# Layer products in two lanes of 64 rows and attention tiles in threes, in a transformer tower of three stages

## The chip, the cores and the metric

One Trainium2 chip, one core. The metric is the device time of one execution in microseconds. The runs of the kernel before took 6822.12, 6826.29 and 6925.46 us, median 6826.29 us.

## What is computed

Everything is float32. Eight sequences of 1024 tokens of 192 features are cut to the 717 tokens with the highest score; the kernel calls their order a sort. Then four layers of attention and a feed-forward part, 12 heads of 16, and at the end a layer of eight experts with routing. The attention layer, cut to what matters:

```python
for i in range(L):                                   # L = 4
    q, k, v, c = (heads(x @ W[i] + b[i]) for W, b in ((Wq, bq), (Wk, bk), (Wv, bv), (Wc, bc)))
    cn = jnp.linalg.norm(c, axis=-1, keepdims=True)
    s1 = 1.0 - jnp.einsum('bhld,bhrd->bhlr', c, c) / (cn * jnp.swapaxes(cn, -1, -2)) + eye
    s2 = jnp.einsum('bhld,bhrd->bhlr', q, k) * scale
    p = 0.5 * jax.nn.softmax(s1, axis=-1) + 0.5 * jax.nn.softmax(s2, axis=-1)
    ctx = jnp.einsum('bhlr,bhrd->bhld', p, v).transpose(0, 2, 1, 3).reshape(B, S, D)
    attn_out = layer_norm(ctx @ Wo[i] + bo[i] + x, g1[i], b1[i])
    h = jax.nn.gelu(attn_out @ Wi[i] + bi[i], approximate=False)      # 192 -> 768
    x = layer_norm(h @ Wo2[i] + bo2[i] + attn_out, g2[i], b2[i])
```

## The kernel before, in words

Three parts run one after the other: the choice of tokens, the layers (`layers`, from line 389), the experts. The change is in the layers alone. A layer of one sequence is a step, so there are 32 steps (STEPS). A sequence is 720 tokens, 6 tiles (T) of 120 (P), two halves (HALF) of 360.

A step walks through 72 attention tiles (STEP_TILES). A tile is 120 keys by 360 queries by 4 heads of one kind: tiles 0 to 35 are those of the cosine scores (the stacks c and d), 36 to 71 those of the dot products (k and q). For each tile TensorE makes the scores of two pairs of heads (`scores`, line 669; each pair in two lanes of 64 rows of the array, 48 or 50 of them used), ScalarE turns each pair into exponentials (line 871), and TensorE multiplies those by the values (`values`, line 690; the 4 heads beside each other in 4 column groups of 32; each product of plain float32 runs as two passes). Each pair of heads has two banks of PSUM of its own, so the scores of a pair wait for ScalarE to have read the tile before. In each tile stand also two products whose row maxima are those of the dot products to come (`maxima`, line 714; VectorE reduces them, line 993).

Everything else is a "job": a product or a transpose into one of three banks of a ring (BANKS, line 375). `take` (line 633) waits until VectorE has freed the bank of the job three before; VectorE takes the jobs in the same order. The jobs of a step are: tail jobs of the step before (`tail_jobs`, line 764: context turned, output projection, norm, turned again, hidden products `mlp_in`, output products `mlp_out`), jobs of the step after (`projection_jobs`, line 784: input turned, Q, K, C and V, C turned), turned sums of the values (`turn_out`) and turned maxima (`turn_max`). `settled` (line 649) waits for all banks to be free, ahead of a product that reads what VectorE has just copied.

Which job stands at which tile is written by hand in tables (lines 328 to 346): `HIDDEN_AT`, for one, has a hidden product of one half of the tokens at tiles 13, 15, ... 35. The tiles go in pairs (line 824): scores and maxima of the first tile, the values of the two tiles before, scores and maxima of the second, then the jobs of both. VectorE, ScalarE and GpSimd follow the same tables. A Q, K, hidden, C/V or output product has its 192 rows in two chunks of 96 (MT, DM), one after the other, so four passes into one bank.

ScalarE's Gelu of the hidden features stands at tile 37 (GELU_AT), that of the whole step in one instruction (line 864). SP issues the DMAs: the split operands of Q, K and C go to DRAM and come back as stacks (`load_stack`, line 541), and the input of a step is loaded two steps ahead, behind the C and V products (line 595).

The terms used below: a first tile is one with values behind its scores, a bare tile one without a job. A bundle is, in the changed kernel, a pair of jobs made together; a trio is three tiles.

## Time and profile before

| what | value |
|---|---|
| median of 3 runs | 6826.29 us (6822.12 to 6925.46) |
| the profiled execution | 6865.85 us, of it span 6864.1 us |
| mean granted clock of TensorE | 0.947 of full speed |
| TensorE busy | 6116.5 us, 89% |
| VectorE busy | 4604.3 us, 67% |
| ScalarE busy | 3536.8 us, 52% |
| GpSimd busy | 1527.9 us, 22% |

Spans and durations below come from that one execution. Its span is what lies between the first and the last instruction; the rest of its time, 1.75 us, lies around it. TensorE's products are pipelined, and the profile's ends for them are modelled, so a busy TensorE isn't one at its peak: the distance from one start to the next tells more than the duration. In a row of the time line, the number behind the x counts instructions that were merged, and the brackets say how long the engine was idle ahead of them and for whom.

### The profile page before, as it was taken

The page shows a single profiled execution, that of the slowest core. Times are in us where ns is not written, and L with a number is a line of the kernel's source. Part 1 is how long each engine was busy: PE and PEld are TensorE (multiplying, and loading weights), DVE is VectorE, ACT ScalarE, POOL GpSimd, SP SyncE. Part 2 cuts the span into 40 slices and gives each one's busy share as a digit, 9 for nine tenths or more (in the row PEclk, how much of TensorE's full clock was granted, in tenths as well). Part 3 has the DMA queues.
Part 4 walks back from the last instruction along what each step waited for, and adds up shares of the span by engine and source line. Part 5 has one row for each costly group of instructions (what it writes and reads, how often), then busy time and mean ns, then how long its engine had stood idle before and what let it go on. Part 6 is the DMA issues. An engine that isn't in the chain of part 4 may idle for free. (4 is left out here: it accounts for less than half of the span.)

```text
span 6864.1 us, 111808 instructions
## 1 busy us (share of the span) xinstructions
PE 6116.5 (89%) x43101; PEld 3279.9 (48%) x43101; DVE 4604.3 (67%) x10951; ACT 3536.8 (52%) x4744; POOL 1527.9 (22%) x647
## 2 busy tenths in 40 slices
PE   0489999999989999999989999999989999998698
PEld 0245454444445554444444445444444545544456
DVE  7667666667767666666666677666766766776344
ACT  0156555555555555555555565555555665556210
POOL 3222222122222222212222222212222222221100
PEclk9899999999999999999999999999999999999777
DMA  3533222333333322333333322233333331232111
GB/s 116 115 66 69 54 50 59 63 66 74 63 74 69 69 49 46 68 67 66 63 74 69 69 53 54 55 67 66 69 74 63 69 65 45 56 62 47 28 39 32
DMA packets 205104, 432.48 MB, mean 63 GB/s; under 512 B 54077, under 2 KB 74757, under 8 KB 204469
## 3 DMA queue, kind: packets, MB, share of 16 engines
q1 hardware_dynamic: 201525, 419.29, 29.3%
q8 instruction: 334, 5.47, 0.4%
q0 software_dynamic: 3072, 6.30, 0.3%
q14 instruction: 173, 1.42, 0.1%
HBM read 284.18 MB, written 139.02 MB: 62 GB/s over the span
## 5 line engine op out<-in xcount | busy, mean ns | idle before, releaser
L871 ACT ACTIVATE la_prob<-la_score 120x720 f32<-120x720 f32 x4608 | 3288.1, 770 | 2665.8 <-PE la_score L631 2657.8
L993 DVE TENSOR_REDUCE la_neg_max<-la_job 120x1 f32<-120x360 f32 (+1 forms) x4608 | 2208.2, 523 | 773.9 <-PE la_job L631 765.8
L631 PE MATMUL la_out<-la_prob,la_v_aug 120*32 120x360 f32 (+1 forms) x18432 | 1702.4, 488 | 0.6 <-ACT la_prob L871 0.6
L631 PE MATMUL la_job<-la_k_stack,la_q_stack 48*120 48x360 f32 x4608 | 946.8, 346 | 82.9 <-DVE la_neg_max L993 52.6
L631 PE MATMUL la_score<-la_q_stack,la_k_stack 50*120 50x360 f32 x4608 | 937.4, 391 | 87.0 <-ACT la_prob L871 64.5
L631 PE MATMUL la_score<-la_c_stack,la_d_stack 48*120 48x360 f32 x4608 | 953.9, 393 | 42.0 <-ACT la_prob L871 36.6
L631 PEld LDWEIGHTS la_out<-la_prob,la_v_aug 120*32 120x32 f32 (+1 forms) x18432 | 491.5, 111 | 684.3 <-issue 576.6
L631 PEld LDWEIGHTS la_score<-la_c_stack,la_d_stack 48*120 48x120 f32 x4608 | 454.0, 185 | 694.2 <-ACT la_prob L871 429.9
L631 PEld LDWEIGHTS la_score<-la_q_stack,la_k_stack 50*120 50x120 f32 x4608 | 435.6, 180 | 642.0 <-ACT la_prob L871 545.4
L1190 POOL TENSOR_TENSOR la_part<-la_opT,la_part 96x1440 fp32r<-96x1440 f32 x96 | 313.2, 3263 | 1578.6 <-DVE la_part L923 1578.6
L631 PEld LDWEIGHTS la_job<-la_k_stack,la_q_stack 48*120 48x120 f32 x4608 | 535.0, 186 | 189.9 <-DVE la_neg_max L993 103.8
L631 PE MATMUL la_job<-la_featT,la_wi 96*128 96x360 f32 x1536 | 568.7, 495 | 36.9 <-DVE la_featT L898 36.9
L1203 POOL TENSOR_TENSOR la_c_norm<-la_c_norm,la_minus_half 120x72 f32<-120x72 f32 x32 | 380.4, 11889 | 527.8 <-DVE la_c_norm L910 527.8
L631 PE MATMUL la_job<-la_wo,la_hid 128*120 128x192 f32 x2304 | 425.2, 335 | 4.5 <-ACT la_hid L875 4.5
L631 PEld LDWEIGHTS la_job<-la_wo,la_hid 128*120 128x120 f32 x2304 | 368.8, 184 | 48.1 <-issue 29.6
L631 PEld LDWEIGHTS la_job<-la_featT,la_wi 96*128 96x128 f32 x1536 | 279.9, 194 | 219.3 <-DVE la_featT L898 44.7
L934 DVE COPY la_o_sb<-la_out 128x360 f32<-128x360 f32 x384 | 204.4, 532 | 258.8 <-PE la_out L631 258.8
L1017 DVE TENSOR_SCALAR la_hid<-la_job,la_bi_col 128x360 f32<-128x360 f32 x384 | 226.3, 589 | 186.5 <-PE la_job L631 180.5
L964 DVE TENSOR_TENSOR la_x<-la_job,la_resid 120x192 f32<-120x192 f32 (+1 forms) x288 | 121.3, 421 | 331.4 <-PE la_job L631 279.0
L1198 POOL TENSOR_TENSOR la_opT<-la_c_tok 120x1152 f32<-120x1152 f32 x32 | 67.4, 2108 | 944.3 <-DVE la_c_tok L903 944.3
L631 PE MATMUL la_job<-la_wcv,la_xT 96*120 96x384 f32 x768 | 257.8, 493 | 0.0
L645 PE MATMUL la_job<-la_ident,la_x_in 120*96 120x120 f32 x384 | 64.0, 294 | 214.2 <-DMA la_x_in<-state_scratch 187.7
(167 smaller groups left out, 5463.6 us busy)
## 6 DMA issues: line engine op xcount, KB each, us to landing
parts_scratch<-la_part SPq DMA_DIRECT2D x192, 540.0 KB, 5.3
la_q_stack<-parts_scratch SPq DMA_DIRECT2D x576, 90.0 KB, 3.2
la_k_stack<-parts_scratch SPq DMA_DIRECT2D x576, 90.0 KB, 4.0
la_c_stack<-parts_scratch SPq DMA_DIRECT2D x576, 90.0 KB, 4.9
la_d_stack<-parts_scratch SPq DMA_DIRECT2D x576, 90.0 KB, 5.8
la_x_in<-state_scratch SPq DMA_DIRECT2D x32, 540.0 KB, 4.5
la_resid<-state_scratch SPq DMA_DIRECT2D x32, 540.0 KB, 9.4
state_scratch<-la_x SPq DMA_DIRECT2D x32, 540.0 KB, 10.4
```

Of the source, the lines that this page charges most:

```text
L631: return nc.tensor.matmul(out, a, b, start=start, stop=stop)
L645: last = nc.tensor.transpose(job_ps[0:DM, bank, t * P:(t + 1) * P], src[:, half * 3 + t, m * DM:(m + 1) * DM], ident[0:P, 0:P])
L871: nc.scalar.activation(prob[:, at % 3, 2 * pair:2 * pair + 2, :], score_ps[0:P, 2 * pair:2 * pair + 2, 0:HALF], ACT.Exp, scale=-1.0 if at ...
L934: nc.vector.tensor_copy(o_sb[:], out_ps[:, 0:HALF]).then_inc(o_copied, 1)
L964: nc.vector.tensor_tensor(x1[:, rows, :], job_ps[0:P, bank, 0:len(tiles) * D].rearrange("p (t d) -> p t d", d=D), resid[:, rows, :], ALU.a ...
L993: nc.vector.tensor_reduce(neg_max[:, g, half, at:at + 1], keys, AX.XY, ALU.max, negate=True).then_inc(bank_free, 1)
L1017: nc.vector.tensor_scalar(hid[:, m, half * HALF:(half + 1) * HALF], job_ps[:, bank, 0:HALF], bi_col[:, m:m + 1], None, ALU.add).then_inc(b ...
L1190: nc.gpsimd.tensor_tensor(part[1][:, :, :], opT_view, part[0][:, :, :].bitcast(F32), ALU.subtract).then_inc(low_ready, 1)
L1198: nc.gpsimd.tensor_tensor(squares_view, c_flat, c_flat, ALU.mult).then_inc(squared, 1)
L1203: after(nc.gpsimd.tensor_tensor(c_norm[:], c_norm[:], minus_half[:], ALU.pow))
```

## The change

- Products of 192 rows are cut into three chunks of 64 (DC) instead of two of 96. The features are held twice over in height: rows 0 to 63 have the first half of the tokens, rows 64 to 127 the second, and the weights stand in both. `both_lanes` takes two banks and makes both halves alternately. Q, K, C/V, hidden and output projections go through it. The output products after Gelu are as before.
- `turn_features` makes plain products with the identity instead of transposes, two halves beside each other into output rows 0 to 63 and 64 to 127, three banks instead of four. C is turned as before (`turn_operand`).
- The tiles go in threes: scores and maxima of the first, the values of three tiles, scores and maxima of the second, the jobs of the first and second, scores and maxima of the third, its jobs. So values come in 24 bundles a step, not 36, and jobs in up to 48 places.
- Four buffers for the exponentials instead of three; the input tile and the C tile share a buffer, and the input is loaded behind the C loads of SP.
- The tables have new places. Two waits lie apart now that stood together: the turned context at 4 and its products at 6 and 8, the turned x1 at 14 and the first hidden product at 18, the turned input at 10 and Q from 12.
- Weights are loaded in two DMAs each (12 instead of 8 and 14 instead of 10 per layer).

```diff
-CTX_TURNED_AT, MID_TURNED_AT = 3, 12
-PROJ_AT = {4: 0, 5: 1, 6: 2}
-HIDDEN_AT = {13 + 2 * i: i for i in range(2 * FM)}
+CTX_TURNED_AT, MID_TURNED_AT = 4, 14
+PROJ_AT = {6: 0, 8: 1}
+PROJ_TILES = ((0, 1), (2,))
+HIDDEN_AT = {18: 0, 22: 1, 26: 2, 28: 3, 32: 4, 34: 5}
...
-        xT = sb("xT", [DM, MT, S])
-        featT = sb("featT", [DM, MT, S])
+        xT = sb("xT", [2 * LANE, DC, HALF])
+        featT = sb("featT", [2 * LANE, DC, HALF])
...
+        x_in = c_tok = sb("c_tok", [P, T, D])
...
-                if n + 2 < STEPS:
+                if (n + 2) % B == 0 and n + 2 < STEPS:
                     sp.wait_ge(bank_free, jobs_through(n, max(CV_AT)) + BANK_CREDIT)
-                    if n + 2 >= B:
-                        sp.wait_ge(x_stored, 16 * (n + 2 - B + 1))
-                    load_input(n + 2)
-                    if (n + 2) % B == 0:
-                        load_projection(layer_of(n + 2))
+                    load_projection(layer_of(n + 2))
...
+                if n + 2 < STEPS:
+                    sp.wait_ge(bank_free, jobs_through(n, C_TURNED_AT) + BANK_CREDIT)
+                    if n + 2 >= B:
+                        sp.wait_ge(x_stored, 16 * (n + 2 - B + 1))
+                    load_input(n + 2)
...
             def turn_features(ring, src):
 
+                for c in range(DC):
+                    bank = take(ring)
+                    for t in range(3):
+                        for half in range(2):
+                            last = mm(job_ps[half * LANE:(half + 1) * LANE, bank, t * P:(t + 1) * P],
+                                      src[:, half * 3 + t, c * LANE:(c + 1) * LANE], ident[0:P, 0:P])
+                    last.then_inc(bank_full, 1)
...
+            def both_lanes(ring, product, parts=1):
+
+                banks = [take(ring), take(ring)]
+                for i in range(parts):
+                    for c in range(DC):
+                        for half in range(2):
+                            last = product(i, c, half, slice(half * LANE, (half + 1) * LANE), banks[half])
+                            if i == parts - 1 and c == DC - 1:
+                                last.then_inc(bank_full, 1)
...
-                m, half = divmod(i, 2)
-                bank = take(ring)
-                for k in range(MT):
-                    last = mm(job_ps[:, bank, 0:HALF], wi[:, k, m * 128:(m + 1) * 128],
-                              featT[:, k, half * HALF:(half + 1) * HALF], k == 0, k == 1)
-                last.then_inc(bank_full, 1)
+            def mlp_in(ring, m):
+
+                both_lanes(ring, lambda i, c, half, lane, bank: mm(
+                    job_ps[:, bank, 0:HALF], wi[lane, c, m * 128:(m + 1) * 128], featT[lane, c, :], c == 0, c == DC - 1))
...
             for n in range(STEPS):
-                for first in range(0, STEP_TILES, 2):
-                    for at in (first, first + 1):
+                for first in range(0, STEP_TILES, 3):
+                    for at in range(first, first + 3):
                         scores(n, at, 0)
                         maxima(ring, n, at)
                         scores(n, at, 1)
...
+                        if at == first:
+                            if n * STEP_TILES + at:
+                                for tile in range(n * STEP_TILES + at - 3, n * STEP_TILES + at):
+                                    values(*divmod(tile, STEP_TILES))
+                        else:
+                            for i in (first, at) if at == first + 1 else (at,):
+                                jobs(ring, n, i)
...
-                        if pair == 0 and tile >= 3:
-
-                            act.wait_ge(pv_done, tile - 2)
-                        nc.scalar.activation(prob[:, at % 3, 2 * pair:2 * pair + 2, :],
+                        if pair == 0 and tile >= 4:
+
+                            act.wait_ge(pv_done, tile - 3)
+                        nc.scalar.activation(prob[:, at % 4, 2 * pair:2 * pair + 2, :],
```

The order in which TensorE's products stand shows it at two places. The first is in tiles 24 to 26 of a middle step, where hidden products stand alone (la_out are values, la_job from la_k_stack the maxima, la_wi the hidden product; x counts products). Before:

```order
L631 MATMUL la_out<-la_prob,la_v_aug 32x360 x8
L631 MATMUL la_score<-la_c_stack,la_d_stack 120x360 x2
L631 MATMUL la_job<-la_k_stack,la_q_stack 120x360 x2
L631 MATMUL la_score<-la_c_stack,la_d_stack 120x360 x2
L631 MATMUL la_job<-la_featT,la_wi 128x360 x2
L631 MATMUL la_score<-la_c_stack,la_d_stack 120x360 x2
L631 MATMUL la_job<-la_k_stack,la_q_stack 120x360 x2
L631 MATMUL la_score<-la_c_stack,la_d_stack 120x360 x2
L631 MATMUL la_out<-la_prob,la_v_aug 32x360 x8
```

The changed kernel at tiles 21 to 24:

```order
L637 MATMUL la_out<-la_prob,la_v_aug 32x360 x12
L637 MATMUL la_score<-la_c_stack,la_d_stack 120x360 x2
L637 MATMUL la_job<-la_k_stack,la_q_stack 120x360 x2
L637 MATMUL la_score<-la_c_stack,la_d_stack 120x360 x2
L637 MATMUL la_job<-la_featT,la_wi 128x360 x6
L637 MATMUL la_score<-la_c_stack,la_d_stack 120x360 x2
L637 MATMUL la_job<-la_k_stack,la_q_stack 120x360 x2
L637 MATMUL la_score<-la_c_stack,la_d_stack 120x360 x4
L637 MATMUL la_job<-la_k_stack,la_q_stack 120x360 x2
L637 MATMUL la_score<-la_c_stack,la_d_stack 120x360 x2
L637 MATMUL la_out<-la_prob,la_v_aug 32x360 x12
```

Eight products of values became twelve, the two hidden ones of one half became six of both halves, and two tiles follow each other with no values between.

The second place is the output projection at the start of a step (la_max_tok are the turned maxima, la_wo on la_featT the output projection). Before, behind tile 5 and up to tile 7:

```order
L631 MATMUL la_job<-la_wo,la_featT 120x192 x8
L631 MATMUL la_score<-la_c_stack,la_d_stack 120x360 x2
L631 MATMUL la_job<-la_k_stack,la_q_stack 120x360 x2
L631 MATMUL la_score<-la_c_stack,la_d_stack 120x360 x2
L631 MATMUL la_out<-la_prob,la_v_aug 32x360 x8
L631 MATMUL la_score<-la_c_stack,la_d_stack 120x360 x2
L631 MATMUL la_job<-la_k_stack,la_q_stack 120x360 x2
L631 MATMUL la_score<-la_c_stack,la_d_stack 120x360 x2
L734 MATMUL la_job<-la_ident,la_max_tok 72x120 x6
L631 MATMUL la_job<-la_wo,la_featT 120x192 x4
```

And now, from the values behind tile 6 to the jobs of tile 8:

```order
L637 MATMUL la_out<-la_prob,la_v_aug 32x360 x12
L637 MATMUL la_score<-la_c_stack,la_d_stack 120x360 x2
L637 MATMUL la_job<-la_k_stack,la_q_stack 120x360 x2
L637 MATMUL la_score<-la_c_stack,la_d_stack 120x360 x2
L754 MATMUL la_job<-la_ident,la_max_tok 72x120 x6
L637 MATMUL la_job<-la_wo,la_featT 120x192 x12
L637 MATMUL la_score<-la_c_stack,la_d_stack 120x360 x2
L637 MATMUL la_job<-la_k_stack,la_q_stack 120x360 x2
L637 MATMUL la_score<-la_c_stack,la_d_stack 120x360 x2
L731 MATMUL la_job<-la_ident,la_o_sb 120x128 x3
L637 MATMUL la_job<-la_wo,la_featT 120x192 x6
```

The turned maxima stood ahead of the last output products; now they stand ahead of the first ones, which wait for all banks.

On VectorE the hidden copies stood alone behind the maxima of a pair (la_neg_max are the reductions, la_maxT the turned maxima). Before, at tiles 27 to 31:

```order
L1017 TENSOR_SCALAR la_hid<-la_job,la_bi_col 128x360
L993 TENSOR_REDUCE la_neg_max<-la_job 120x1 x4
L1000 TENSOR_TENSOR la_max_tok<-la_neg_max 120x6x4
L1017 TENSOR_SCALAR la_hid<-la_job,la_bi_col 128x360
L993 TENSOR_REDUCE la_neg_max<-la_job 120x1 x2
L934 COPY la_o_sb<-la_out 128x360
L993 TENSOR_REDUCE la_neg_max<-la_job 120x1 x2
```

And now, from tile 26 on:

```order
L1043 TENSOR_SCALAR la_hid<-la_job,la_bi_col 128x360 x2
L1019 TENSOR_REDUCE la_neg_max<-la_job 120x1 x4
L1026 TENSOR_TENSOR la_max_tok<-la_neg_max 120x6x4
L1043 TENSOR_SCALAR la_hid<-la_job,la_bi_col 128x360 x2
L1019 TENSOR_REDUCE la_neg_max<-la_job 120x1 x4
L960 COPY la_o_sb<-la_out 128x360
L1019 TENSOR_REDUCE la_neg_max<-la_job 120x1 x2
```

The two copies of a bundle follow each other, ahead of the maxima of the tile behind them.

## Rows read from the trace of the kernel before

**Rows 1.** The page: span, and busy time by engine.
```profile
span 6864.1 us, 111808 instructions
...
PE 6116.5 (89%) x43101; PEld 3279.9 (48%) x43101; DVE 4604.3 (67%) x10951; ACT 3536.8 (52%) x4744; POOL 1527.9 (22%) x647
```

**Rows 2.** ScalarE's Gelu by its source line, whole span: first and last start.
```profile
L864 ACT ACTIVATE la_hid<-la_hid x31: 3802/3804/3807, 574.3 to 6303.2; 128x4320 f32<-128x4320 f32 x31
```

**Rows 3.** Windows of one step: PE, PEld, DVE, ACT, POOL busy, PEclk, DMA share, GB/s.
```profile
2385.80:2425.60 39.80, 34.69 (x242) 18.30 (x242) 27.51 (x71) 17.71 (x25) 4.19 (x4) 0.91 0.43 84
2425.60:2488.20 62.60, 61.34 (x437) 30.38 (x436) 44.60 (x93) 34.44 (x48) 14.45 (x5) 1.00 0.12 37
2488.20:2576.70 88.50, 84.12 (x639) 46.06 (x638) 59.80 (x147) 57.22 (x75) 26.23 (x8) 0.94 0.39 72
```

**Rows 4.** Timeline of PE, a bare pair: start us, us, engine, line, operation.
```profile
2385.81 0.43 PE L631 MATMUL la_score<-la_c_stack,la_d_stack 48*120 48x360 f32 x2 [0.54 <-ACT la_prob L871]
...
2388.17 0.42 PE L631 MATMUL la_score<-la_c_stack,la_d_stack 48*120 48x360 f32 x2
2388.43 0.33 PE L631 MATMUL la_job<-la_k_stack,la_q_stack 48*120 48x360 f32 x2
2388.59 0.33 PE L631 MATMUL la_score<-la_c_stack,la_d_stack 48*120 48x360 f32 x2
2389.46 0.43 PE L631 MATMUL la_score<-la_c_stack,la_d_stack 48*120 48x360 f32 x2 [0.54 <-ACT la_prob L871]
```

**Rows 5.** Timeline of PE, pairs with a K and a hidden job.
```profile
2455.69 0.43 PE L631 MATMUL la_score<-la_c_stack,la_d_stack 48*120 48x360 f32 x2
...
2459.69 1.37 PE L631 MATMUL la_job<-la_featT,la_wi 96*128 96x360 f32 x4
...
2461.00 0.42 PE L631 MATMUL la_score<-la_c_stack,la_d_stack 48*120 48x360 f32 x2
...
2461.68 1.42 PE L631 MATMUL la_out<-la_prob,la_v_aug 119*32 119x360 f32 x16
2463.03 0.43 PE L631 MATMUL la_score<-la_c_stack,la_d_stack 48*120 48x360 f32 x2
...
2463.72 1.48 PE L631 MATMUL la_job<-la_featT,la_wi 96*128 96x360 f32 x4
2465.13 0.43 PE L631 MATMUL la_score<-la_c_stack,la_d_stack 48*120 48x360 f32 x2
```

**Rows 6.** Timelines of ACT, a pair with a hidden job, a bare pair.
```profile
2461.46 1.43 ACT L871 ACTIVATE la_prob<-la_score 120x720 f32<-120x720 f32 x2 [1.84 <-PE la_score L631]
...
2509.90 2.76 ACT L871 ACTIVATE la_prob<-la_score 120x720 f32<-120x720 f32 x4 [0.62 <-PE la_score L631]
```

**Rows 7.** Timeline of DVE, hidden copy and maxima.
```profile
2461.11 0.59 DVE L1017 TENSOR_SCALAR la_hid<-la_job,la_bi_col 128x360 f32<-128x360 f32 x1 [0.62 <-PE la_job L631]
2461.62 0.97 DVE L993 TENSOR_REDUCE la_neg_max<-la_job 120x1 f32<-120x357 f32 x2
```

**Rows 8.** Timeline of PE, a second maximum that waits for its bank.
```profile
2411.46 0.42 PE L631 MATMUL la_job<-la_k_stack,la_q_stack 48*120 48x360 f32 x1 [0.53 <-DVE la_neg_max L993]
```

**Rows 9.** Timeline of PE, first hidden product behind the turned features.
```profile
2431.81 1.48 PE L631 MATMUL la_job<-la_featT,la_wi 96*128 96x360 f32 x4 [1.17 <-DVE la_featT L898]
```

**Rows 10.** Timelines of PE and DVE, the first of the C and V jobs.
```profile
2490.92 8.00 PE L631 MATMUL la_job<-la_wcv,la_xT 96*120 96x384 f32 x24
...
2492.51 0.36 DVE L903 TENSOR_TENSOR la_c_tok<-la_job,la_bcv 120x192 f32<-120x192 f32 x1 [0.68 <-PE la_job L631]
2492.78 0.35 DVE L904 TENSOR_TENSOR la_v_next<-la_job,la_bcv 120x192 f32<-120x192 f32 x1
```

**Rows 11.** Windows around the falls of the clock, columns as in rows 3.
```profile
2414.90:2423.00 8.10, 7.25 (x34) 2.92 (x33) 2.57 (x6) 1.92 (x3) 0.00 (x0) 0.58 0.01 2
2423.00:2429.00 6.00, 6.00 (x41) 2.91 (x39) 5.32 (x15) 2.98 (x5) 3.33 (x2) 1.00 0.00 0
2567.60:2573.30 5.70, 5.70 (x31) 2.60 (x31) 2.31 (x6) 3.24 (x5) 0.00 (x0) 0.51 1.07 150
```

More of the change, by code:

```diff
@@ L846, in _ @@
             settled(ring)
-            for i in range(3):
-                output_projection(ring, i)
+            for tiles in PROJ_TILES:
+                output_projection(ring, tiles)
             pe.wait_ge(normed1, T * STEPS)
@@ L851, in _ @@
             settled(ring)
[L852 to L853 removed]
+            for m in range(FM):
+                mlp_in(ring, m)
             for t in range(T):
@@ L1076, in tail @@
                 if at in HIDDEN_AT:
-                    take_hidden(ring, HIDDEN_AT[at])
+                    for half in range(2):
+                        take_hidden(ring, 2 * HIDDEN_AT[at] + half)
                 if at in MLP_OUT_AT:
@@ L1114, in projection, with jobs @@
                     split_high(3 * n + 3)
+            def jobs(ring, n, at):
+                if at in MAX_JOINED_AT:
+                    join_max(ring, MAX_JOINED_AT[at])
+                if at in MAX_TURNED_AT:
+                    take_turned_max(ring, MAX_TURNED_AT[at], n)
+                if at % T == 2 and n * STEP_SPANS + at // T:
+                    kind, gh = divmod((at // T - 1) % STEP_SPANS, SPANS)
+                    add_out(ring, kind, gh)
+                if at in V_PLACED_AT and n + (at > KINDS_SLOTS) < STEPS:
+                    place_v(V_PLACED_AT[at])
+                if n:
+                    tail(ring, n - 1, at)
+                if n + 1 < STEPS:
+                    projection(ring, n + 1, at)
             for n in range(STEPS):
-                for first in range(0, STEP_TILES, 2):
+                for first in range(0, STEP_TILES, 3):
                     take_maxima(ring, n, first)
@@ L1143, in _ @@
             dve.wait_ge(x_stored, 16 * (STEPS - 1))
-            for t in range(0, T, 2):
-                take_rows(ring, (t, t + 1))
+            for tiles in PROJ_TILES:
+                for half in range(2):
+                    take_rows(ring, [t + 3 * half for t in tiles])
             row_moments(moments1)
```

192 lines of the change are left out of this document (89 added, 103 removed).

## The prediction

> **What bounds the kernel now.** I read the page first: TensorE is busy for 89% of the span, VectorE 67%, ScalarE 52% [rows 1]. A busy TensorE here is a queue of dependent work, so the next view is time by stage. ScalarE's Gelu runs once per step, 31 times from 574.3 to 6303.2 us [rows 2]: (6303.2 − 574.3) / 30 = 191.0 us a step. So 30 of the 32 steps, each with a tail and a projection, hold 5,729 of 6,864 us, and I work out one step. The one that I read begins at 2385.8 us and takes 39.8 us for tiles 0 to 11, 62.6 for tiles 12 to 35, 88.5 for tiles 36 to 71, 190.9 in sum, at a granted clock of 0.91, 1.00 and 0.94 [rows 3].
>
> Then the order of time on TensorE. A first tile takes 2.03 us (2461.00 to 2463.03: scores, maxima and scores 0.68, then the values of two tiles, 1.35) [rows 5]. A bare second tile, one with no job behind it, takes 1.29 (2388.17 to 2389.46), 0.54 of it idle for ScalarE [rows 4]. That is the round from a score to the next use of its bank: 0.46 until ScalarE starts (2461.00 to 2461.46), 0.77 for one exponential, 0.06 back; exponentials in a row follow each other every 0.66 to 0.67 (four in 2.76) [rows 6]. Behind a bare tile the first tile takes 2.36 (2385.81 to 2388.17), so a bare pair costs 3.65 where ScalarE has to catch up [rows 4]. A pair with one hidden job (2461.00 to 2465.13) takes 4.13, and a second job in the same pair adds 1.18 (a K and a hidden job, 2455.69 to 2461.00, 5.31) [rows 5]. So half of a job's 1.2 us is hidden by what ScalarE needs anyway. Each of the 4 passes of a job takes 0.303, and a change of the array's shape some 0.10 on the way in and as much on the way out: 0.69 from the tile's start to the job (0.26 + 0.16 + 0.26, where two products that need no change start 0.16 apart [rows 4]), and 1.41 for the job, not 1.21 [rows 5].
>
> **The job banks.** There are three, and a job needs the bank of the job three before it. VectorE frees a maximum's bank 0.36 + 0.53 + 0.05 = 0.95 us after its product starts, that of the second 0.45 later (two reductions in 0.97) [rows 7]; it frees a hidden job's 0.59 + 0.05 + 0.05 after its product ends (end 2461.06, start 2461.11) [rows 5, 7]. Now a tile issues two maxima and then mostly one job, whose bank is free. Where VectorE is late, TensorE stands: 0.53 idle ahead of the second maximum at 2411.46 [rows 8].
>
> **Part 1, products in two lanes.** A product of 192 rows goes from 2 chunks of 96 to 3 of 64, with the two halves of the tokens beside each other. Score products of two lanes already share one stretch (two products, 0.16 us of start to start, [rows 4]); that products in four passes do so too is not in the trace. If they do, two jobs take 3 × 2 passes × 0.303 = 1.82 instead of 8 × 0.303 = 2.42. Per step that is 2 Q, 2 K, 6 hidden bundles, 3 for C and V, 2 of the output projection: some 8.9 us less stream, and some 3.4 us less for about 17 exits and entries of another shape. If they don't, a bundle takes 3.64.
> But a bundle needs two banks at once. It stands behind two maxima, so one of its banks is that of the tile's first maximum: free at 0.26 + 0.95 = 1.21 after the tile's start, where TensorE would be ready at 0.59. Loss 0.62, and 0.10 for weights that are not loaded ahead (the second score product starts 0.26 after the first, the later ones 0.16 [rows 4]). Both halves end with the last pass, so both banks fill together: the next tile's second maximum finds its bank free 0.85 after the tile's start where it wants 0.26, and the second score pair behind it goes at 1.11 instead of 0.42. The chain through ScalarE (0.46 + 0.77 + 0.06) then lets the first tile behind it have its second score at 1.11 + 1.29 = 2.40 instead of 1.71. So a trio with one bundle in its middle tile takes 3.13 + 1.29 + 3.33 = 7.75.
> The Trainium skill, TensorEngine Tiling, Performance Considerations, warns that tiling speeds up TensorE but not the evacuation of PSUM, which may become the bottleneck; by that rule the 8.9 us don't arrive. The trace has 0.59 us on VectorE against a half of 0.91 on TensorE, so not its throughput but the wait for two banks at once is what decides here.
>
> **Part 2, slots in threes.** 24 bundles of values in place of 36: 12 × (0.10 + 0.03 + 0.096 + 0.10) = 3.9 us less for changes of shape. The first tile of a trio takes 2.03 + 2 × 0.303 = 2.64, 2.96 behind a bare tile. Against that two tiles in a row stand without values, and where both are bare ScalarE sets 1.29 + 1.38, with 2.89 behind: 5.6 us a trio, against 1.5 × 3.65 = 5.5 now. The gain of fewer bundles is lost there. The fourth probability buffer lets ScalarE run past it without a wait; no wait for a probability buffer shows now, so it is 0.
>
> **Part 3, what moves.** Feature transposes become plain products, 18 products in two passes over 120 tokens, two halves beside each other in lanes of output rows: 18 × 0.10 = 1.8 us if the lanes overlap as those of the values do (16 in 1.42 [rows 5]), 3.6 if not; and 3 banks in place of 4, whose fourth waited. I take 1.8. The waits for the copies at 2431.81 (1.17) [rows 9], and those like it ahead of the output projection and of Q, 4.8 us a step, go, since the products now come a tile or more later. In their place the first output product waits for all earlier banks, among them the two of the turned maxima: two maxima until 1.6, then four VectorE operations over 360 columns at about 0.53, the price of the reduction of as many [rows 7], so TensorE, ready at 1.8, goes on at 3.85, and the tile ends at 5.9. The input is loaded later on SP, behind the C loads, into the buffer of C; it is wanted at the eleventh tile, some 25 us into the step, and the 36 C loads ahead of it go out before the step's end, so I take 0; should it be late, each us is one us. The 8 more weight DMAs, four times in all, have the whole half step as cover; without it a few us a layer.
>
> **The sum for a step**, trio by trio with those numbers (middle, last, next first tile). Tiles 0 to 11: 5.6; ctx turned in the middle 2.7 + 1.3 + 3.0 = 7.0; turned maxima and first output products 5.9 (above), then a last tile of 4.9, since its own turned values and the second output products wait for VectorE's sums of rows and statistics of the first (about 0.55 + 2 × 0.36 a half) and then for the tile's two maxima behind them (ready at 2.2, free at 3.8, 1.1 of products), and 3.4 for the next first tile, in sum 14.2; x turned behind the moments 7.9. Sum 34.7 (now 39.8). Tiles 12 to 35: 11.2 (Q0 behind all banks, x1 turned), 7.75, 11.1, 7.75, 11.6, 7.75, 10.1, 7.75. Those of 11 have a bundle in both tiles: 3.13, or 3.6 where it waits for all banks, then 4.2 (second maximum at 0.85, its bank back 1.40 later and behind two hidden copies, so at 2.2, then 0.10 + 1.82), then 3.33; 0.9 more where VectorE's split (0.9) stands ahead of those maxima. Sum 75.0 (now 62.6, with 3 Q halves fewer, 3.6). Tiles 36 to 71: C and V 9.2 + 2.0 + 2.9 = 14.1 (now 8.00 for 24 passes; VectorE's two operations take 0.36 and 0.35, 0.62 with their overlap, and start some 0.05 after the product, so each of the two later bundles waits about 0.95 [rows 10]); four trios with an output tile in the middle 7.1 to 7.4, 28.7; two with it last 7.6; maxima and C turned 9.7; four bare 22.4. Sum 90.1 (now 88.5). Together 199.8.
>
> **The clock.** The 8.1 us from 2414.9 went at a clock of 0.58, and the 5.7 from 2567.6, tiles 68 and 69, at 0.51 [rows 11]. A bare pair at full clock takes 3.65; this one lost 2.05, and the pair ahead of it, begun at 2561.8, about as much; the other stretch lost about 3.4 (8.1 × 0.42): 7.5 us a step. Both falls to 1.2 GHz came after waits of 0.5 to 0.9 us for VectorE. The new schedule has such waits in 15 places a step. So it costs from 0 to about 17 (four falls at 4.1). I charge 5 us, a little less than now, since the feature transposes and the longest waits go. So 204.8 − 191.0 = 13.8 × 30 = 414 us; the first and last step, the last tail's six hidden bundles and C about 10. On the profiled execution's 6865.9 that is 7290. It stood 40 above the median of 6826.3, so the forecast is **7250 us**.
>
> **Rivals.** (a) The clock stays up. Then 199.8 − 191.0 = 8.8 × 30 + 10 = 274, 7100. For it: 36 feature transposes go, one of the two falls follows them. Against: x1's transposes ran at full clock from 2423 [rows 11]. The Trainium skill, TensorE: Matmul & The Clock Gate, Part 4, says that transposes don't count as activity for the gate; by that rule the first fall goes with them. (b) VectorE frees the banks in time or ScalarE covers the waits: 13 bundles give back 1.1 each, 14.3, so 190.5 a step, about 6820, no change. For it: half of a job is covered now. (c) Both: 190.5 − 5 − 1 gives 184.5 a step, 6640, faster: one mechanism with its place in tiles 12 to 35, decided where the wait of the second maximum behind a bundle is under 0.2 us. (d) The passes of the lanes don't overlap, or half clock holds through the trios: + 1.82 × 13 = 24 a step, 7970.
>
> **How the numbers follow.** My forecast 0.48, (a) 0.17, (b) 0.15, (c) 0.14, (d) 0.06. The bound for faster or slower is 2%, which is about what a measurement of this kernel tells from no change (6690 to 6963). (c) lies at the lower bound and gives 0.14 faster, (b) 0.15 within, the others 0.71 slower. The range 6700 to 7600 leaves out (c) and (d), 0.2 together.
>
> **What would show it.** Right: first passes of two lanes start within 0.01 us of each other; a trio with one hidden bundle in 7.4 to 8.0; the second maximum behind it 0.5 us late, named as a wait for the hidden copy; ScalarE's Gelu every 200 to 210 us; TensorE's idle on VectorE up by 10 us a step or more. Wrong: Gelu every 190 or less; bundles that start 0.6 after their tile; a clock of 1.0 throughout; or passes of a lane that follow the other's.

## The result, and the profile after

The changed kernel took 7588.8 us, median of 4 runs (7578.0 to 7602.3), beside 6848.6 for the kernel before on the same chip: a ratio of 1.110, interval 1.104 to 1.116. It is slower by 740 us, where 424 were forecast. The page (columns as in [rows 1]):

```profile
span 7576.3 us, 120895 instructions
...
PE 6283.7 (83%) x47453; PEld 3498.8 (46%) x47453; DVE 4589.7 (61%) x10887; ACT 3555.8 (47%) x4744; POOL 1524.9 (20%) x647
```

TensorE stands more than before (83% busy against 89%), in a longer span, and its work is spread over more products. ScalarE's Gelu by its line gives the step, as in [rows 2]: (6990.0 − 599.7) / 30 = 213.0 us, in place of 191.0 and of the 204.8 forecast. 30 × 22.0 = 660 of the 712 us by which the span grew lie there.

```profile
L884 ACT ACTIVATE la_hid<-la_hid x31: 3803/3805/3806, 599.7 to 6990.0; 128x4320 f32<-128x4320 f32 x31
```

The same step, in the windows of [rows 3] (tiles 0 to 11, 12 to 35, 36 to 71):

```profile
2607.10:2644.40 37.30, 31.68 (x287) 19.47 (x289) 23.28 (x60) 17.09 (x24) 3.68 (x3) 0.86 0.46 99
2644.40:2722.70 78.30, 66.31 (x513) 36.06 (x511) 47.82 (x101) 35.17 (x48) 14.87 (x6) 0.96 0.10 30
2722.70:2819.60 96.90, 85.46 (x653) 46.16 (x650) 59.74 (x149) 57.48 (x76) 26.20 (x8) 0.93 0.36 64
```

Forecast were 34.7, 75.0 and 90.1, with 5 for the clock on top. The middle window holds ten bundles and grew by 15.7 with PE busy for only 5.0 more: waits. Its close-up, a trio with one hidden bundle in its middle tile, on PE and then on DVE:

```profile
2679.11 0.43 PE L637 MATMUL la_score<-la_c_stack,la_d_stack 48*120 48x360 f32 x2
2679.38 0.33 PE L637 MATMUL la_job<-la_k_stack,la_q_stack 48*120 48x360 f32 x2
2679.54 0.33 PE L637 MATMUL la_score<-la_c_stack,la_d_stack 48*120 48x360 f32 x2
2680.41 2.05 PE L637 MATMUL la_job<-la_featT,la_wi 64*128 64x360 f32 x11 [0.55 <-DVE la_neg_max L1019]
...
2683.15 0.42 PE L637 MATMUL la_job<-la_k_stack,la_q_stack 48*120 48x360 f32 x1 [0.36 <-DVE la_hid L1043]
...
2686.91 0.42 PE L637 MATMUL la_score<-la_c_stack,la_d_stack 48*120 48x360 f32 x2
```
```profile
2679.74 0.96 DVE L1019 TENSOR_REDUCE la_neg_max<-la_job 120x1 f32<-120x357 f32 x2 [1.77 <-PE la_job L637]
2682.50 1.09 DVE L1043 TENSOR_SCALAR la_hid<-la_job,la_bi_col 128x360 f32<-128x360 f32 x2 [1.80 <-PE la_job L637]
```

The tile starts at 2679.11 and its bundle 1.30 later, 0.55 of it idle for a reduction: it needs the bank of the tile's first maximum. The twelve passes take 1.62 to the next tile's score at 2682.03, so the lanes overlap. The two hidden copies fill VectorE from 2682.50 on, and the second maximum, 1.12 behind the new tile's start, waits for the first of them. From 1000 to 6000 us of the span (us in total, times, longest) TensorE's largest waits were 69.3 us for ScalarE and 41.7 (77 times) for a maximum's bank before, and are now:

```profile
PE la_job L637 <- DVE la_neg_max L1019: 224.8, 370, 1.4
PE la_score L637 <- ACT la_prob L891: 150.2, 320, 0.5
PE la_job L637 <- DVE la_maxT L1037: 58.6, 68, 2.0
PE la_job L637 <- DVE la_hid L1043: 47.7, 141, 0.4
```

That is the mechanism of the forecast. What it does not account for is the clock: 0.86, 0.96 and 0.93 in the three windows, against 0.91, 1.00 and 0.94. A mean of c over t us is 2 × (1 − c) × t at half clock, and at most half of that is lost: 15.1 us of this step after, 8.9 before. The half clock of the step lies in five stretches (the windows 2626.1 to 2629.4, 2632.9 to 2639.6, 2646.6 to 2649.8, 2711.4 to 2714.7 and 2803.6 to 2817.1 are all at 0.50). The first begins in TensorE's longest wait of the step, ahead of the first output product, and the longest in tile 66, where 0.61 of waiting for a maximum's bank follows two bare tiles:

```profile
2626.31 3.74 PE L637 MATMUL la_job<-la_wo,la_featT 64*120 64x192 f32 x24 [1.96 <-DVE la_maxT L1037]
...
2803.66 0.65 PE L637 MATMUL la_job<-la_k_stack,la_q_stack 48*120 48x360 f32 x1 [0.61 <-DVE la_neg_max L1019]
```
```profile
2626.10:2629.40 3.30, 3.09 (x20) 3.12 (x22) 0.11 (x1) 0.00 (x0) 0.00 (x0) 0.50 0.00 0
2803.60:2817.10 13.50, 13.17 (x74) 5.50 (x76) 5.62 (x14) 5.20 (x8) 4.90 (x2) 0.50 1.05 156
```

### The profile page after: what moved, and what is told of

Read it like the earlier page. It is cut to its first block and busy times, and to the rows that moved or that the text cites. A ratio compares the mean times of both kernels' runs of the same rounds, so it can differ in the third digit from the quotient of the medians.

```text
span 7576.3 us, 120895 instructions
## 1 busy us (share of the span) xinstructions
PE 6283.7 (83%) x47453; PEld 3498.8 (46%) x47453; DVE 4589.7 (61%) x10887; ACT 3555.8 (47%) x4744; POOL 1524.9 (20%) x647
## 5 line engine op out<-in xcount | busy, mean ns | idle before, releaser
L637 PE MATMUL la_out<-la_prob,la_v_aug 120*32 120x360 f32 (+1 forms) x18432 | 1786.1, 527 | 0.0
L637 PE MATMUL la_job<-la_k_stack,la_q_stack 48*120 48x360 f32 x4608 | 1162.9, 362 | 221.5 <-DVE la_hid L1043 63.3
L637 PE MATMUL la_score<-la_q_stack,la_k_stack 50*120 50x360 f32 x4608 | 1014.8, 415 | 200.0 <-ACT la_prob L891 178.7
L637 PE MATMUL la_score<-la_c_stack,la_d_stack 48*120 48x360 f32 x4608 | 1094.9, 431 | 63.0 <-ACT la_prob L891 42.6
L637 PEld LDWEIGHTS la_out<-la_prob,la_v_aug 120*32 120x32 f32 (+1 forms) x18432 | 563.8, 119 | 833.5 <-issue 629.0
L637 PEld LDWEIGHTS la_job<-la_k_stack,la_q_stack 48*120 48x120 f32 x4608 | 613.2, 191 | 527.4 <-DVE la_hid L1043 119.2
L637 PE MATMUL la_job<-la_featT,la_wi 64*128 64x360 f32 x2304 | 432.6, 509 | 135.9 <-DVE la_neg_max L1019 131.2
L637 PEld LDWEIGHTS la_job<-la_featT,la_wi 64*128 64x128 f32 x2304 | 244.9, 198 | 263.0 <-DVE la_neg_max L1019 180.0
L637 PE MATMUL la_job<-la_wcv,la_xT 64*120 64x384 f32 x1152 | 213.0, 500 | 66.9 <-DVE la_v_next L930 49.3
L637 PE MATMUL la_job<-la_wo,la_featT 64*120 64x192 f32 x1152 | 176.0, 472 | 110.1 <-DVE la_maxT L1037 54.8
## 6 DMA issues: line engine op xcount, KB each, us to landing
state_scratch<-la_x SPq DMA_DIRECT2D x32, 540.0 KB, 11.8
```

The costliest lines, as they stand in the source:

```text
L637: return nc.tensor.matmul(out, a, b, start=start, stop=stop)
```

## The experiments

All with the time of the kernel before beside them, on one chip per group: its median was 6848.6 us beside the change, 6850.1 beside e1 to e4, 6873.9 beside e5 to e8 and 6865.8 beside e9 to e12, so medians of different groups compare to some 25 us only. "us a step" is the distance of the Gelus as above; busy and idle are TensorE's from the first Gelu to the last, by step; the clock is that between 1000 and 6000 us.

| run | median us | ratio to before | us a step | busy, idle | clock |
|---|---|---|---|---|---|
| before | 6849 to 6874 | 1 | 191.0 | 178.7, 12.3 | 0.96 |
| the change | 7588.8 | 1.110 | 213.0 | 183.5, 29.5 | 0.93 |
| e1 change, in pairs | 7013.9 | 1.024 (1.019 to 1.028) | 194.0 | 169.9, 24.1 | 0.98 |
| e2 before, in threes | 7437.4 | 1.085 (1.079 to 1.092) | 207.4 | 187.6, 19.8 | 0.92 |
| e3 before, identity products | 6815.7 | 0.994 (0.991 to 0.997) | 188.4 | 178.3, 10.2 | 0.99 |
| e4 change, halves in a row | 7696.9 | 1.127 (1.119 to 1.134) | 216.5 | 191.8, 24.8 | 0.92 |
| e5 e2 with filler | 7489.5 | 1.089 (1.081 to 1.098) | 209.0 | 189.5, 19.5 | 0.92 |
| e6 change with filler | 7640.1 | 1.107 (1.096 to 1.117) | 215.2 | 188.0, 27.2 | 0.92 |
| e7 change, short maxima | 7161.3 | 1.041 (1.033 to 1.049) | 198.8 | 172.4, 26.4 | 0.97 |
| e8 before, spaced | 6742.4 | 0.981 (0.973 to 0.988) | 185.7 | 176.6, 9.1 | 1.00 |
| e9 e8 in threes | 7359.0 | 1.072 (1.068 to 1.076) | 205.0 | 186.3, 18.7 | 0.95 |
| e10 e8, weights earlier | 6711.1 | 0.977 (0.973 to 0.981) | 185.2 | 176.6, 8.6 | 1.00 |
| e11 before, short maxima | 6735.4 | 0.982 (0.977 to 0.988) | 185.7 | 173.1, 12.6 | 0.97 |
| e12 e1, short maxima | 6746.3 | 0.982 (0.977 to 0.986) | 186.4 | 167.5, 18.9 | 0.98 |

**e1 and e2: one part alone.** e1 is the changed kernel whose tiles go in pairs again:

```diff
-                for first in range(0, STEP_TILES, 3):
-                    for at in range(first, first + 3):
+                for first in range(0, STEP_TILES, 2):
+                    for at in range(first, first + 2):
```

> The changed kernel with its tiles in pairs again: values of two tiles, jobs behind the second. Theory of the banks (a bundle needs two banks at once and fills both at once): most of the loss stays, since each of the 15 bundles a step still waits 0.6 us or more ahead of it and 0.7 behind it: a step of 200 to 206 us, 7150 to 7350 us in all. Rival, the threes are the cause: then the step falls below 190 us and the time to 6850 or less.

e2 is the kernel before in threes, with the same loop, four buffers of exponentials, and the input in C's buffer.

> The kernel before with its tiles in threes and four probability buffers (input and C share a buffer, as they must for room), products in chunks of 96 and the tables of before. Theory: two tiles in a row with no values between bring ScalarE's round and low clock into the bare trios at the end of the step; the 24 bundles of values save 3.9 us a step, the bare trios lose about 8 to 10, so 6950 to 7100 us. Rival, the threes gain and only the lanes lose: 6740 us.

e1 gave 7014, between the two theories; e2 gave 7437, far above both. Neither had seen where most of the time was: the threes cost 587 us on the kernel before (e2 less 6850, the median beside it) and 575 on the changed one (7589 − 7014), while lanes, new tables and feature products together, in pairs, cost 164. e1 and the change differ in the order of tiles alone, so the 575 are the order's. The lanes do save stream: TensorE is busy 8.8 us a step less in e1 than before, and idle 11.8 more. And the 164 flatter them, since spread tables and identity products gain by themselves (e8 below): e1's step is 8.3 us above that of e8.

**e3: the transposes.** The 48 transposes of features are made as products with the identity.

```diff
-                            last = nc.tensor.transpose(job_ps[0:DM, bank, t * P:(t + 1) * P],
-                                                       src[...], ident[0:P, 0:P])
+                            last = mm(job_ps[0:DM, bank, t * P:(t + 1) * P],
+                                      src[...], ident[0:P, 0:P])
```

> The kernel before with plain products with the identity in place of the transposes of context, input, x1 and C. Each of 48 transposes a step becomes two passes, 4.8 us a step more at most. If transposes don't count as activity for the clock, the fall behind the input's transposes goes (3.4 us a step less) and the granted clock of tiles 8 to 11 is 1.0: 6830 to 6900 us in all. If the fall comes from TensorE's waits, it stays, and the time is 6900 to 7000 us.

It is 14 us under the range of its first theory and 0.6% faster than the kernel before. Its windows of step 11, cut as in [rows 3]:

```profile
2357.80:2395.40 37.60, 33.36 (x264) 19.91 (x264) 27.75 (x71) 17.73 (x25) 4.19 (x3) 1.00 0.46 90
2395.40:2458.40 63.00, 62.21 (x449) 31.78 (x448) 44.98 (x94) 34.54 (x48) 14.42 (x5) 1.00 0.12 37
2458.40:2544.00 85.60, 81.15 (x651) 46.03 (x652) 60.11 (x147) 56.99 (x75) 26.27 (x8) 1.00 0.34 67
```

Tiles 0 to 11 ran at 0.91 before and at 1.00 here, although TensorE has 22 more products in them. The Trainium skill's sentence, TensorE: Matmul & The Clock Gate, Part 4, that transposes don't count as activity, agrees with this. It does not show it alone: the waits around the transposes moved too, and the fall of tiles 66 to 69, with no feature transpose near it, is gone from this step as well.

**e4: do the lanes overlap?** The two halves of a bundle are issued one behind the other.

```diff
-                for i in range(parts):
-                    for c in range(DC):
-                        for half in range(2):
+                for half in range(2):
+                    for i in range(parts):
+                        for c in range(DC):
```

> The changed kernel with the halves of a bundle one behind the other instead of alternately, so that they don't overlap: 12 passes at 0.303 us, 3.64, in place of 1.82, but the first half's bank fills 1.8 us earlier and the next tile's second maximum need not wait. Theory of the banks: of the 1.82 us some 0.7 come back for each of 15 bundles, so 15 to 20 us a step more, 8050 to 8250 us. Rival, the passes of two lanes gain nothing from standing beside each other: the same time as the changed kernel, 7590 us.

108 us more than the change, 3.5 a step, and not 500. The timeline of PE at a hidden bundle shows why:

```profile
2746.84 2.05 PE L637 MATMUL la_job<-la_featT,la_wi 64*128 64x360 f32 x9 [0.54 <-DVE la_neg_max L1019]
2748.46 0.60 PE L637 MATMUL la_score<-la_c_stack,la_d_stack 48*120 48x360 f32 x1
2748.54 0.77 PE L637 MATMUL la_job<-la_featT,la_wi 64*128 64x360 f32 x2
2748.90 0.32 PE L637 MATMUL la_job<-la_k_stack,la_q_stack 48*120 48x360 f32 x1
2749.14 0.46 PE L637 MATMUL la_job<-la_featT,la_wi 64*128 64x360 f32 x1
```

Nine products start in the first 1.6 us, more than one lane's six at 0.303 each: the second lane begins while the first still works. And the next tile's score (2748.46) starts in the lane that is done while the other has three passes to go. The order of issue inside a bundle costs 1.4%; that the lanes don't overlap, the first half of rival (d), is out.

**e5 and e6: is it that bare tiles are thin?** In bare second and third tiles both maxima products are issued twice.

```diff
-                    mm(job_ps[0:P, bank, 0:HALF], ...).then_inc(bank_full, 1)
+                    for i in range(1 if at % 3 == 0 or busy else FILL):
+                        last = mm(job_ps[0:P, bank, 0:HALF], ...)
+                    last.then_inc(bank_full, 1)
```

> The kernel before in threes (as in e2), and in every second or third tile of a trio that has no job both maxima products are issued twice into the same bank, so that TensorE multiplies where it would stand for ScalarE. The doubled product repeats work and changes no result. e2 took 7437 us at a mean granted clock of 0.899, and its step 11 had 27 us at half clock against 17 in before's. Theory: in threes two bare tiles in a row are a thin stretch, and the half clock follows from it. Then the filler takes away most of what e2 has over before there (about 5 to 8 us a step, 150 to 240 us), at a price of 0.03 to 0.16 a bare tile (some 22 of them, 1 to 3 us a step): 7250 to 7350, clock 0.94 or more. Rival: the falls follow the waits for VectorE (jobs of 2 us and more behind settled banks), which the filler doesn't touch: 7440 to 7530, clock still 0.90.

> The changed kernel with the same doubled maxima products in bare second and third tiles. The changed kernel took 7589 us at a clock of 0.911. If thin stretches of bare tiles set the half clock: 7300 to 7450 with a clock of 0.94 or more. If waits for banks set it: 7590 to 7690, clock still 0.91.

Both came out as their rival said: no clock back. They took 52 and 51 us more than e2 and the change, but in a group in which the kernel before took 24 more; the ratios (1.089 for 1.085, 1.107 for 1.110) differ by less than their intervals are wide. The filler is small (two products in each of 19 and 25 tiles of a step), so this tells only that so little doesn't help.

**e7, e11, e12: the banks.** VectorE's reductions read 30 of 120 keys, so that the kernel leaves three quarters of the keys out of its maxima; one takes 0.24 us in place of 0.52.

```diff
-                    keys = job_ps[...].rearrange("p (t k) -> p t k", t=3)[:, :, 0:P if half == 0 else LAST]
+                    keys = job_ps[...].rearrange("p (t k) -> p t k", t=3)[:, :, 0:30]
```

> The changed kernel, whose reductions of the maxima read only 30 of the 120 keys of each of the three key tiles (90 numbers in place of 360 or 357), so that it leaves out three quarters of the keys in the maxima. A reduction then takes about 0.25 us in place of 0.53 and a maximum's bank comes back about 0.28 us earlier, the second one's about 0.5 earlier. Bank theory: each of the 14 to 18 bundles a step starts about 0.3 earlier and the second maximum behind it some more (VectorE comes to the copies earlier), 5 to 9 us a step, 150 to 270 us with the waits alone, so 7320 to 7440, and less still if falls of the clock go with the waits. TensorE's waits named for the maxima (224.8 us between 1000 and 6000) fall by half or more. Rival: the time is set by the threes and the clock, and waits for banks only stand where ScalarE would be waited for anyway: 7540 to 7600.

> The kernel before with reductions of the maxima that read 30 of 120 keys per tile (as e7; three quarters of the keys left out of the maxima). e7 took 428 us off the changed kernel. If banks bind through bundles, before loses little by its reductions: its waits for the maxima's banks are 41.7 us between 1000 and 6000, so 6760 to 6850. If short reductions help any kernel alike (VectorE is the bound of all, or the clock comes back): 6450 to 6600.

> The changed kernel in pairs (e1, 7014 us) with the short reductions of e7 (three quarters of the keys left out of the maxima). Here the lanes are looked at without most of the bank wait and without the threes. If the lanes lose by banks alone, the stream that they save (8.9 us a step by the working, 12 with the changes of shape) comes to light: 6500 to 6700, below the kernel before with the same reductions. If the pairs of banks cost through the hidden copies or through ScalarE too, not through the reductions: 6850 to 7000.

The changed kernel became 428 us shorter by that, e1 268, the kernel before 130 (from the median beside it). Not all of it is banks: the changed kernel's clock rose from 0.93 to 0.97 too, which by the formula above is up to 8.9 of the 14.2 us that its step became shorter. In e7 the trio with one hidden bundle goes like this on PE:

```profile
2532.13 0.42 PE L637 MATMUL la_score<-la_c_stack,la_d_stack 48*120 48x360 f32 x2
2532.39 0.33 PE L637 MATMUL la_job<-la_k_stack,la_q_stack 48*120 48x360 f32 x2
2532.56 0.32 PE L637 MATMUL la_score<-la_c_stack,la_d_stack 48*120 48x360 f32 x2
2533.15 2.05 PE L637 MATMUL la_job<-la_featT,la_wi 64*128 64x360 f32 x11 [0.28 <-DVE la_neg_max L1019]
...
2535.89 0.42 PE L637 MATMUL la_job<-la_k_stack,la_q_stack 48*120 48x360 f32 x1 [0.36 <-DVE la_hid L1043]
```

The bundle starts 1.02 after its tile in place of 1.30: exactly the 0.28 that one reduction is shorter. The wait of the next second maximum for the hidden copy is the same 0.36, as it should be. TensorE's waits for maxima's banks, between 1000 and 6000 us in e7, fell from 224.8 to:

```profile
PE la_job L637 <- DVE la_neg_max L1019: 89.8, 250, 0.8
```

11 us separate e12 from e11, so with cheap reductions the lanes and what came with them cost nothing, and with the real ones 164. But they bring nothing either. The windows of 1000 to 6000, e11 and then e12, show the trade:

```profile
1000.00:6000.00 5000.00, 4656.76 (x35144) 2502.33 (x35144) 2546.70 (x8297) 2926.93 (x3947) 1198.51 (x431) 0.97 0.32 66
```
```profile
1000.00:6000.00 5000.00, 4486.25 (x38695) 2510.53 (x38695) 2501.76 (x8218) 2953.55 (x3932) 1195.98 (x430) 0.98 0.33 67
```

TensorE is busy for 171 us less in e12, the saved stream (5.6 us a step by the table), and idles for as much: for maxima's banks (71.5 against 20.7), turned maxima, hidden copies and copies of C and V, all VectorE's. Three rows of e12's waits:

```profile
PE la_job L637 <- DVE la_maxT L1036: 69.4, 77, 2.0
PE la_job L637 <- DVE la_hid L1042: 62.1, 162, 0.8
PE la_job L637 <- DVE la_v_next L929: 51.9, 81, 0.8
```

e7 and e12 also differ in the order of tiles alone. With short reductions the threes cost 415 us, 12.4 a step, where they cost 575 with the real ones.

**e8, e9, e10: threes on a spread table.** e2's trace named 4.7 us a step of waits at the split of Q, on a table made for pairs, so the table and not the order might have been the cause. e8 takes such waits out of the kernel before: e3's products, the tables spread, and the last norm in two portions.

```diff
-CTX_TURNED_AT, MID_TURNED_AT = 3, 12
-PROJ_AT = {4: 0, 5: 1, 6: 2}
+CTX_TURNED_AT, MID_TURNED_AT = 4, 16
+PROJ_AT = {6: 0, 7: 1, 8: 2}
...
-X_TURNED_AT, C_TURNED_AT = 8, 57
-QUERY_AT = {9: 0, 10: 1, 11: 2, 14: 3}
+X_TURNED_AT, C_TURNED_AT = 10, 57
+QUERY_AT = {12: 0, 13: 1, 14: 2, 15: 3}
...
-                if at == NORM2_AT:
-                    norm_rows(moments2, rstd2, normed2, n)
+                if at in (NORM2_AT, NORM2_AT + 2):
+                    norm_rows(moments2, rstd2, normed2, n, range(3) if at == NORM2_AT else range(3, T))
```

> The kernel before, in pairs and with products of 96 rows, with three edits: plain identity products for the feature transposes (as e3), the tables spread so that each job stands a tile or more behind what it needs (context turned at 4, output products at 6 to 8, x at 10, Q from 12, x1 at 16, hidden from 18), and the six operations of the last norm of a step split over tiles 63 and 65. e3 took 6816 us. Theory: waits for copies, operands and the norm are what is left beside the round with ScalarE, and they bring the half clock behind them: 3 to 7 us a step less, 6600 to 6720, clock 0.98. Rival: the jobs that are moved together in tiles 18 to 35 cost as much as the waits did (a second job in a pair costs 1.18): 6790 to 6860.

> e8 (products of 96 rows, identity products, spread tables, last norm split) in threes with four probability buffers, x and C in one buffer as in the changed kernel. e8 took 6742 us, e2 (threes on the tables of before) 7437. e2's trace names 4.7 us a step of waits for the split of Q (one of 3.7) and 2.0 for turned tokens, with half clock behind them, on tables made for pairs. If threes are dear only through waits and the clock behind them: the bare rounds cost 1 to 3 us a step (a bare trio 5.25 against 1.5 x 3.33 = 5.0), so 6760 to 6900, clock 0.96 or more. If threes cost what e2 shows whatever the table: e8 + 560 to 600, 7300 or so, clock 0.90.

> e8 with the output and first MLP weights and their bias columns of the next layer loaded on SP half a step earlier (behind the projection loads' place), where TensorE's first output product waited 20.4 us for the last of these columns in three places between 1000 and 6000 (four layer changes in all). Theory: the wait goes and nothing else moves: 25 to 35 us less than e8, 6700 to 6720 beside e8's 6742. Rival: the bulk loads push the stack loads of the next step back on the queue, and that costs as much: 6735 to 6780.

e8 is 132 us faster than the kernel beside it, with no half clock left in the step shown below, though somewhat slower than expected: tiles 12 to 35 took 67.9 us below where e3's took 63.0, so the jobs crowded into them took some of it back. e10 adds the earlier loads, 31 us less than e8, in another group of runs and with intervals that overlap, so the size expected but not secured; it is the best version found, 2.3% below the kernel before (1.9 to 2.7). e9 took 617 us more than e8, a little above the value of its rival theory. But it is not free of waits: from 1000 to 6000 us TensorE stood 64.6 us (48 times, up to 1.6) for VectorE's work on the context (la_ctx), of which e8's list has nothing, 71.5 for maxima's banks against 43.8, and 174.6 for ScalarE against 72.7. The step in the same three windows, e8 and then e9:

```profile
2329.50:2362.00 32.50, 29.62 (x252) 18.28 (x252) 25.00 (x62) 17.72 (x25) 4.17 (x3) 1.00 0.64 120
2362.00:2429.90 67.90, 65.97 (x460) 33.82 (x458) 49.10 (x102) 34.63 (x48) 14.45 (x5) 1.00 0.12 34
2429.90:2514.60 84.70, 81.04 (x651) 45.89 (x650) 60.07 (x147) 56.95 (x75) 26.26 (x8) 1.00 0.35 67
```
```profile
2542.70:2576.50 33.80, 29.39 (x252) 18.27 (x252) 24.99 (x63) 16.95 (x25) 4.20 (x3) 1.00 0.57 115
2576.50:2653.90 77.40, 70.54 (x458) 35.06 (x458) 51.10 (x101) 34.98 (x49) 14.38 (x5) 0.96 0.10 30
2653.90:2747.80 93.90, 86.10 (x651) 47.55 (x650) 61.38 (x147) 56.30 (x75) 26.23 (x8) 0.95 0.35 61
```

The same numbers of products, 20.0 us more. TensorE is busy for 9.4 of them and idle for 10.6; by the formula the clock takes at most 7.8. At full clock in both, tiles 36 to 47 show a small price of the order; again e8, then e9:

```profile
2429.90:2461.50 31.60, 30.82 (x223) 16.98 (x222) 20.52 (x49) 22.71 (x27) 3.22 (x2) 1.00 0.08 18
```
```profile
2653.90:2686.50 32.60, 30.53 (x223) 17.10 (x222) 21.17 (x50) 22.51 (x27) 5.16 (x2) 1.00 0.00 1
```

1.0 us in twelve tiles, and 1.3 in tiles 0 to 11, also at full clock. That doesn't extend to the step: tiles 12 to 35 grew by 9.5, of which the clock takes at most 3.1. Further on, tiles 63 to 68 of e9 took 16.1 us at 0.79, and tiles 62 to 67 of e8 11.0 at 1.00. From tile 64 to the values at tile 66, on e9's PE, and the window of those values:

```profile
2732.14 0.60 PE L631 MATMUL la_score<-la_q_stack,la_k_stack 50*120 50x360 f32 x2
...
2733.61 0.43 PE L631 MATMUL la_score<-la_q_stack,la_k_stack 50*120 50x360 f32 x2 [0.53 <-ACT la_prob L875]
...
2734.93 0.43 PE L631 MATMUL la_score<-la_q_stack,la_k_stack 50*120 50x360 f32 x2 [0.24 <-ACT la_prob L875]
...
2735.95 3.69 PE L631 MATMUL la_out<-la_prob,la_v_aug 119*32 119x360 f32 x24
```
```profile
2735.95:2739.35 3.40, 3.40 (x26) 0.99 (x24) 1.44 (x4) 0.92 (x2) 2.68 (x2) 0.50 1.07 141
```

Two bare tiles, with TensorE idle for 0.53 and 0.24, and then the 24 products of the values take 3.69, where those of tile 45 in the same step took 2.02: at a clock of 0.50 they ran at 1.2 GHz. In pairs one bare tile stands between two dense stretches; in threes it is two, and the dense stretch behind them is half as long again, so it pays more when the clock has fallen. But only two of the five stretches at half clock in this step, at tiles 48 and 66, stand behind two bare tiles. The others, at tiles 15, 27 and 63, stand behind waits of 1.56, 1.09 and 1.05 us for VectorE, here the first and the last:

```profile
2588.51 0.42 PE L631 MATMUL la_job<-la_k_stack,la_q_stack 48*120 48x360 f32 x1 [1.56 <-DVE la_ctx L958]
...
2589.03 3.72 PE L631 MATMUL la_out<-la_prob,la_v_aug 120*32 120x360 f32 x24
...
2727.76 0.86 PE L631 MATMUL la_job<-la_k_stack,la_q_stack 48*120 48x360 f32 x2 [1.05 <-DVE la_neg_max L997]
...
2728.72 3.48 PE L631 MATMUL la_out<-la_prob,la_v_aug 120*32 120x360 f32 x24
```

So e9 doesn't settle its question: the waits and the clock behind them are still in it.

## Why the prediction was right, and its size wrong

- **Direction: right; the time at the edge of its range.** Gelu came every 213.0 us, above the 200 to 210 given there, and 7588.8 lies 11 us inside the upper end of 7600, less than the groups of runs differ among themselves. That the range holds it is luck; that the change is clearly slower isn't.
- **Lanes overlap: right.** 1.62 from the bundle's start to the next tile where 1.82 was forecast, the lanes free of each other (e4).
- **A bundle waits for two banks: right,** 1.30 after its tile for 1.31 forecast, and the second maximum behind it 1.12 after the next for 0.85 forecast. The trio with a bundle in its middle, counted as there (middle, last, next first tile), took 7.80 (2679.11 to 2686.91) for 7.75. e7 shows the cause by its dose: one reduction shorter by 0.28, the bundle earlier by 0.28.
- **The clock: the term that was mis-sized.** "I charge 5 us, a little less than now, since the feature transposes and the longest waits go." The windows allow 15.1, against 8.9 in the step before. Less that bound the three windows are 32.1, 75.2 and 90.1, where 34.7, 75.0 and 90.1 were forecast, 197.4 for 199.8 in sum. So the sum by trios held to 2.4 us and the 7.7 by which the step exceeded 204.8 are the clock's, as far as the bound was reached; in the longest stretch it nearly was, since TensorE was busy for 13.17 of the 13.50 us and 24 products of values took 3.83 there, 2.02 at full clock. The reason given contradicts the working: the longest wait did not go, Part 3 itself has TensorE ready at 1.8 and going on at 3.85, and the trace has it, 1.96 us long, and within it the clock fell.
- **The threes at nothing: wrong.** Part 2 has their gain of 3.9 us lost in the bare trios and no more. But the order alone makes 19.0 of the 22.0 us a step (e1 against the change), and the lanes with all else 3.0. In four pairs of runs the threes cost 19.0, 16.4, 19.3 and 12.4 us a step (e1 and the change, before and e2, e8 and e9, e12 and e7). For the same products TensorE was busy 13.6, 8.9, 9.7 and 4.9 longer and idle 5.4, 7.5, 9.6 and 7.5 longer. The clock, by the formula, takes at most 11.0, 9.0, 10.2 and 2.2 of them, each to about 2, as clocks are given to 0.01. So roughly half is clock with the real reductions, less with the short ones, and the rest is waiting for ScalarE and VectorE. The working gives trios as wholes, so how much of this was in their prices can't be read from it.
- **Rival (a), the clock stays up: wrong** in the change; but e1, at 0.98, is nearly that case for pairs. **(b) and (c), banks in time:** no, and e12 shows that even with short reductions the saved stream turns into other waits for VectorE. **(d):** the lanes overlap, and half clock doesn't hold through the trios.
- **Waits for copies that go, and the input load at nothing: right in the main.** TensorE's waits for context, turned tokens and turned features (la_ctx, la_xT, la_featT), 98.5 us from 1000 to 6000 before, are 28.2 in the change, so 3.8 and 1.2 a step where 4.8 were to go, and no wait for the input shows. Tiles 0 to 11 took 37.3 for 39.8, and 33.1 in e1.

Open is what of the threes makes the clock fall: that two bare tiles stand in a row, how long the values behind them are, or the waits for VectorE. The last is the working's own reason. Right behind or in such waits begin four of the five stretches of the change's step, with 1.96, 1.06, 0.42 and, behind two bare tiles, 0.61 us just ahead; and with short reductions the same threes ran at 0.97. The filler was too small to tell, a filler in the idle time itself was not tried, and no run has threes without waits for VectorE. e2 and e9 also hold the shared buffer and the later input load; the 575 between e1 and the change don't.

## What to carry to other kernels

Add a change's waits and thin stretches up once more for the clock: a wait that the working itself forecasts must stand in the clock's term too. An order that saves instructions (3.9 us a step here by the working) can cost several times as much in waits and clock (12 to 19 us). A product made in pairs needs its buffers in pairs; count the time until the second one is free, and what the consumer does with two results that come at once. And where a kernel mixes two changes, run each alone before judging either.

## What the runs showed of the hardware

- Two lanes of 64 rows run free of each other also in products of two passes: nine passes start within 1.62 us, where one lane starts one every 0.303, and a lane that is done takes the next tile's score while the other has three passes to go (e4).
- The same products took 19.0 us a step more by the order of tiles alone (e1 against the change). In the step of e9 that I read, TensorE fell to 1.2 GHz (0.50) five times, three times behind waits of 1.05 to 1.56 us for VectorE and twice behind two bare tiles with idle times of 0.53 and 0.24 us.
- A reduction of 120 rows by 360 columns took VectorE 0.52 us, by 90 columns 0.24 (e7).
- Replacing 48 transposes a step by plain products, two passes each, made the kernel before 0.6% faster, with the first fall of the clock gone from the step that I read.
